# A fourth one-by-one row of the last head, split between SyncE and ScalarE

## The chip, the cores and the metric

The kernel runs on one NeuronCore of a Trainium2 chip. The metric is the device time of one execution in microseconds (us), taken as the median of several runs. TensorE, VectorE, ScalarE, GpSimd and SyncE are called PE, DVE, ACT, POOL and SP, as the profile does.

## The reference

The input is 128 graphs of 64 nodes with 128 features each. Four layers follow one another: graph attention, a product-key memory with causal attention, a graph convolution and a small feed-forward layer for selected nodes. The part around the change is the memory. For each node and each of eight heads, 16 rows of a keys table and the same 16 rows of a values table are picked, weighted by a softmax and summed:

```python
kv_scores, indices = _pk(x, Wq_pk, pk_keys)        # 16 rows for each node and head, with weights
offsets = jnp.arange(HEADS, dtype=indices.dtype) * NUM_KV
ind = indices + offsets[None, None, :, None]
k = jnp.einsum('bnhk,bnhkd->bnhd', kv_scores, keys_table[ind])
v = jnp.einsum('bnhk,bnhkd->bnhd', kv_scores, values_table[ind])
sim = jnp.einsum('bihd,bjhd->bhij', q, k)          # then causal softmax, times v, times Wo
```

## The kernel before

The nodes are cut into 64 tiles of 128 (two graphs each). The two tables lie side by side in memory, so one row of the joint table is 1 KB (128 key and 128 value features). The kernel is written without a planner: each engine has its own program, and semaphores order them. Each tile is a step of 24 turns, three for each of the eight heads. In a step on tile `t`, the memory rows of `t` are fetched and weighted, while the front layers of the next tile (`nxt`) and the back layers of the tile before (`prev`) are worked off in between, at turns fixed by the `T_...` numbers.

Rows reach the chip in two ways. POOL's `gathers` (line 428) issues one indirect DMA for each head and pick; one such gather brings the picked row of all 128 nodes into `rows`. It waits for `choice_ready` (the picks, written by DVE's `pair_weights` in two halves of four heads) and for `kv_done` of the head that used the same one of four slots. The last head (`SIDE_HEAD`, 7) is treated otherwise: its first `SIDE` = 3 picks are left out of POOL's list by `SIDE_GROUPS` (line 33), so POOL has 7 x 16 + 13 = 125 gathers in a tile. These three picks are fetched into `side` node by node, one 1 KB DMA each. SP issues picks 0 and 1 (`side_rows`, line 362: 256 DMAs, in groups of 32 whose addresses are loaded into registers first) and ACT issues pick 2 (`fetch_some`, line 793: 128 DMAs, eight in each of the 16 turns of `T_FETCHES`, line 338). Both wait until the addresses are there (`side_ready`, line 608 and following, one multiplication on DVE behind a transposition on PE) and until PE has used the single `side` buffer for the tile before (`side_done`).

ACT's program in a turn is: the `diagonals` of the next head (line 780: five or six copies of the identity scaled by a pick's weights, 16 for each head), then a copy or an exponential of the attention, then the fetches of `fetch_some` if the turn has any (line 892), then `copy_kv` at the last turn of a head, then work of `nxt` and `prev`. An instruction that waits for a semaphore holds up everything behind it on its engine.

PE's `weigh` (line 983) multiplies, for each pick, the diagonal matrix with the fetched rows and sums in PSUM. It waits for the diagonals, for the rows of a third of a head, and in the last third of head 7 also for all DMAs of SP (`sp_landed`) and ACT (`act_landed`). SP's program in a tile is: load the inputs of the tile after next, store the tile before, then `side_rows`.

Of the kernel before, what the change touches and what calls it, by code (L numbers as in the profile page):

```python
# [11 lines left out]
U8 = mybir.dt.uint8  # L12
I32 = mybir.dt.int32

P = 128
# [3 lines left out]
TOPK = 16  # L19
# [7 lines left out]
NG = len(ROW_GROUPS)  # L27

SIDE_HEAD = H - 1
SP_ROWS = 2  # L30
ACT_ROWS = 1
SIDE = SP_ROWS + ACT_ROWS
SIDE_GROUPS = ((SIDE, 8), (8, 12), (12, TOPK))
ROW_BYTES = 2 * D * 4
LOADED = 32
TURNS = H * NG
# [60 lines left out]
def build(nc, x, adj, gat_wT, gat_a, wq_pk, keysT, wq, table, wo, w_msg, w_upd, bias, wr, br, w1, b1, w2, b2, out):  # L97
    TILES = x.shape[0] // P
    ctx = ExitStack()
    with ctx:  # L100
# [236 lines left out]
        T_SIDE = 20  # L337
        T_FETCHES = (0, 1, 2, 4, 5, 6, 7, 8, 9, 10, 11, 12, 15, 16, 17, 18)

# [6 lines left out]

        def fetch(queue, kind, t, j, q0, q1, landed):

            _, picks = nc.values_load_multi_w_load_instructions(
                side_at[j:j + 1, t.p, q0:q1], engines=(kind,), min_val=0, max_val=(H * NKEY * NKEY - 1) * ROW_BYTES,  # L350
                skip_runtime_bounds_check_because="it is made of two keys' numbers and a head's")
            for q in range(q0, q1):
                queue.dma_start(side[q:q + 1, j, :].bitcast(U8),
                                table_bytes[bass.ds(picks[q - q0], ROW_BYTES)].unsqueeze(0)).then_inc(landed, 16)

        @block.sync
        def _(sp):
# [4 lines left out]
            def side_rows(t):  # L362
                sp.wait_ge(side_ready, t.n + 1)

                sp.wait_ge(side_done, t.n + 1)
                sp.sem_inc(side_go, 1)
                for j in range(SP_ROWS):
                    for q0 in range(0, P, LOADED):
                        fetch(sp, mybir.EngineType.SP, t, j, q0, q0 + LOADED, sp_landed)

# [394 lines left out]
        def _(act):  # L765
# [13 lines left out]

            def diagonals(t, h, group):  # L780
                if group == 0 and h % QUAD == 0:
                    act.wait_ge(choice_ready, t.n * 2 + h // QUAD + 1)
                j0, j1 = ROW_GROUPS[group]
                for j in range(j0, j1):
                    ins = A.activation(diag[:, h % 2, j, :], ident[:, :], ACT.Copy, scale=row_w[:, t.p, h, j:j + 1])  # L785
                if j1 == TOPK:
                    ins.then_inc(diag_ready, 1)

            def copy_kv(t, h):
                act.wait_ge(kv_done, t.n * H + h + 1 + SLOTS)  # L790
                A.copy(kv_sb[:, h % 4, :], ps_kv[h % 2][:, 0:2, :].rearrange("p a b -> p (a b)")).then_inc(kv_copied, 1)  # L791

            def fetch_some(t, n):
                if n == 0:
                    act.wait_ge(side_ready, t.n + 1)

                    act.wait_ge(side_done, t.n + 1)
                    act.sem_inc(side_go, 1)
                each = P * ACT_ROWS // len(T_FETCHES)
                j, q = divmod(n * each, P)  # L800
                fetch(act, mybir.EngineType.Activation, t, SP_ROWS + j, q, q + each, act_landed)

# [75 lines left out]
            def step(prev, t, nxt):  # L878
                for turn in range(TURNS):
                    h, group = divmod(turn, NG)  # L880

                    if h + 1 < H:
                        diagonals(t, h + 1, group)
                    elif nxt:
                        diagonals(nxt, 0, group)
                    of, k, part = pair_at(prev, t, turn)
                    if of:
# [3 lines left out]
                        if part == 3: copy_oT(of, k)  # L891
                    if turn in T_FETCHES: fetch_some(t, T_FETCHES.index(turn))
                    if group == NG - 1:
# [77 lines left out]
        def _(pe):  # L971
# [11 lines left out]
            def weigh(t, h, group):  # L983
# [9 lines left out]
                if j1 == TOPK and h == SIDE_HEAD:  # L993
                    pe.wait_ge(sp_landed, (t.n + 1) * (16 * P * SP_ROWS))
                    pe.wait_ge(act_landed, (t.n + 1) * (16 * P * ACT_ROWS))
                    for j in range(SIDE):
# [237 lines left out]
```

## Time and profile before

| | |
|---|---|
| median of 3 runs | 10129.47 us (10127.38 to 10130.54) |
| the profiled execution: its own time | 10131.02 us |
| the profiled execution: span from first to last instruction | 10129.3 us |
| POOL busy | 7600.7 us, 75% |
| PE busy | 6584.1 us, 65% |
| DVE busy | 4337.1 us, 43% |
| ACT busy | 3752.1 us, 37% |
| granted TensorE clock | 0.828 of full speed |

Busy time does not hold the time in which an engine's sequencer loads registers or issues DMAs. These issues stand in the trace as instructions of SPq, ACTq and POOLq, and the time that an engine's next instruction waited for them is put down to "issue". The rows on which the prediction rests stand in a section below.

### The profile page before, as it was taken

To read this page: it belongs to the slowest core of one execution; us is meant where nothing else is said; L and a number is where in the kernel's file an instruction comes from. 1 tells how busy PE (TensorE), PEld (TensorE's weight loads), DVE (VectorE), ACT (ScalarE), POOL (GpSimd) and SP (SyncE) were. 2 spreads that over 40 slices of the span, in tenths; PEclk is the share of its full clock that TensorE was granted. 3 is DMA by queue.
4 is the path that set the end of the run, shared out by engine and by line. 5 is a ranking of instruction groups with operands and counts; after the bars stand their busy time and mean duration, and the time that the engine had idled before them with its cause. 6 is when DMAs were issued, how large, how long until landed. Compare 5 with 4: busy or idle time off the path is not lost.

```text
span 10129.3 us, 152360 instructions
## 1 busy us (share of the span) xinstructions
PE 6584.1 (65%) x26240; PEld 5301.1 (52%) x26240; DVE 4337.1 (43%) x20554; ACT 3752.1 (37%) x12801; POOL 7600.7 (75%) x8017
## 2 busy tenths in 40 slices
PE   5666666666666666666666666666666666666666
PEld 4555555555555555555555555555555555555554
DVE  4434435344343443443534434344344453443432
ACT  3333333333333333333333333333333333333333
POOL 6777777777777777777777777777777777777776
PEclk7887888888888888888888888888888887888887
DMA  3333333333333333333333333333333333333333
GB/s 100 109 109 109 110 109 109 109 109 110 109 109 109 110 110 109 110 110 109 109 109 109 109 109 109 109 109 109 109 109 110 109 109 109 109 109 109 109 109 90
DMA packets 466302, 1099.17 MB, mean 109 GB/s; under 512 B 164608, under 2 KB 208768, under 8 KB 465152
## 3 DMA queue, kind: packets, MB, share of 16 engines
q0 software_dynamic: 384000, 1049.09, 36.1%
q1 hardware_dynamic: 64768, 30.30, 1.2%
q10 hardware_dynamic: 16384, 8.42, 0.3%
q14 instruction: 912, 7.47, 0.2%
q8 instruction: 238, 3.90, 0.2%
HBM read 1082.99 MB, written 4.19 MB: 107 GB/s over the span
## 4 chain that ended last, share of the span: by engine, by line
POOL 71%; issue 23%; PE 3%; DVE 1%; DMA 1%; POOLq 0%; ACT 0%; DVEq 0%; ACTq 0%
POOL rows L438 71%; PE ps_kv L975 2%; DMA rows<-in_table_dram,row_idx 1%; DVE hid_e L666 0%; PE ps_sim L975 0%; PE ps_c L975 0%; POOLq L434 0%; PE ps_hid L975 0%; PE ps_at L975 0%; DVE best_u L531 0%; DVE best_u L543 0%; POOLq L435 0%; DVE best L539 0%; DVE hid_g L667 0%; DVE pair_left L567 0%
## 5 line engine op out<-in xcount | busy, mean ns | idle before, releaser
L438 POOL DMA_INDIRECT rows<-in_table_dram,row_idx x8000 | 7596.7, 950 | 2484.0 <-issue 2469.0
L975 PE MATMUL ps_kv<-rows,diag 128*128 128x256 f32 x16000 | 5049.4, 478 | 2756.1 <-DMA rows<-in_table_dram,row_idx 2730.2
L975 PEld LDWEIGHTS ps_kv<-rows,diag 128*128 128x128 f32 x16000 | 3751.6, 242 | 3747.8 <-DMA rows<-in_table_dram,row_idx 1971.4
L785 ACT ACTIVATE diag<-ident,row_w 128x128 f32<-128x128 f32 x8192 | 2542.4, 390 | 319.1 <-issue 311.0
L470 DVE TENSOR_TENSOR at_sm<-ps_at,causal 128x256 f32<-128x256 f32 x256 | 108.7, 425 | 1553.6 <-PE ps_at L975 1553.6
L461 DVE SCALAR_TENSOR_TENSOR ln_c<-ln_r,ln_ve 128x1 f32<-128x1 f32 x256 | 56.6, 221 | 1526.7 <-ACT ln_r L772 1526.7
L791 ACT COPY kv_sb<-ps_kv 128x256 f32<-128x256 f32 x512 | 190.2, 371 | 1091.1 <-PE ps_kv L975 675.4
L812 ACT ACTIVATE at_p<-at_sm,at_negmax 128x128 f32<-128x128 f32 x512 | 201.3, 394 | 1025.5 <-DVE at_negmax L472 1025.2
L522 DVE MAX8 best<-ps_sim 128x8 f32<-128x128 f32 x1024 | 229.8, 284 | 353.3 <-PE ps_sim L975 350.5
L588 DVE TENSOR_TENSOR apart<-ps_pair,top_place 128x640 f32<-128x640 f32 (+1 forms) x256 | 355.4, 1388 | 13.8
L591 DVE TENSOR_REDUCE row_f<-apart 128x32 f32<-128x640 f32 (+1 forms) x256 | 354.9, 1386 | 8.8
L776 ACT COPY xnT<-ps_c 128x128 f32<-128x128 f32 x256 | 67.9, 265 | 751.4 <-issue 743.5
L975 PE MATMUL ps_sim<-keys_sb,qpT 128*128 128x256 f32 x1024 | 282.5, 399 | 87.0 <-ACT qpT L854 81.1
L807 ACT COPY kT_sb<-ps_at 128x256 f32<-128x256 f32 x256 | 94.5, 369 | 604.7 <-PE ps_at L1012 604.7
L975 PE MATMUL ps_c<-w_sb,hid_g 128*128 128x128 f32 x512 | 143.7, 430 | 259.5 <-DVE hid_g L667 259.5
L491 DVE SCALAR_TENSOR_TENSOR edge<-edge_raw 128x64 f32<-128x64 f32 x64 | 14.9, 233 | 656.9 <-ACT edge_raw L835 656.9
L624 DVE TENSOR_SCALAR deg_c<-ps_c 128x1 f32<-128x1 f32 x64 | 10.1, 158 | 666.5 <-PE ps_c L975 646.9
L531 DVE FIND_INDEX8 best_u<-best,ps_sim 128x8 uint32<-128x128 f32 x1024 | 278.8, 291 | 0.8
L526 DVE MATCH_REPLACE8 left<-best,ps_sim 128x128 f32<-128x128 f32 x1024 | 275.8, 281 | 0.0
L543 DVE FIND_INDEX8 best_u<-best,left 128x8 uint32<-128x128 f32 x1024 | 273.3, 286 | 0.0
L858 ACT ACTIVATE top_e<-top_d 128x64 f32<-128x64 f32 x128 | 32.8, 256 | 629.7 <-DVE top_d L578 623.2
L975 PE MATMUL ps_kv<-side,diag 128*128 128x256 f32 x384 | 143.0, 527 | 182.9 <-DMA rows<-in_table_dram,row_idx 182.9
(152 smaller groups left out, 6832.1 us busy)
## 6 DMA issues: line engine op xcount, KB each, us to landing
side<-in_table_dram SPq DMA_DIRECT2D x16384, 1.0 KB
side<-in_table_dram ACTq DMA_DIRECT2D x8192, 1.0 KB
rows<-in_table_dram,row_idx POOLq DMA_INDIRECT x8000, 2.8
x_in<-in_x_dram SPq DMA_DIRECT2D x64, 64.0 KB
out_dram<-out_sb SPq DMA_DIRECT2D x64, 64.0 KB, 1.8
adj_in<-in_adj_dram SPq DMA_DIRECT2D x64, 32.0 KB
wq_pk_sb<-in_wq_pk_dram SPq DMA_DIRECT2D x1, 512.0 KB, 4.3
keys_sb<-in_keysT_dram SPq DMA_DIRECT2D x2, 256.0 KB, 5.3
```

The costliest lines, as they stand in the source:

```text
L438: pool.indirect_dma_start(out=rows[:, slot, j, :], out_offset=None, in_=table, in_offset=bass.IndirectOffsetOnAxis(ap=row_idx[:, t.p, h, j ...
L470: then(V.tensor_tensor(at_sm[:, :, :], ps_at[:, 2:4, :], causal[:, :].unsqueeze(1).to_broadcast([P, 2, P]), ALU.add))
L522: mark(V.max(best[:, e, side, 0:8], ps_sim[q % 2][:, c, :]))
L526: mark(V.match_replace(left[:, c, :], best[:, e, side, 0:8], ps_sim[q % 2][:, c, :], NEG_TAKEN))
L531: ins = V.max_index(best_u[:, e, side, 0:8], best[:, e, side, 0:8], ps_sim[q % 2][:, c, :])
L543: mark(V.max_index(best_u[:, e, side, 8:16], best[:, e, side, 8:16], left[:, c, :]))
L588: then(V.tensor_tensor(apart[:, :, :, 0:n], ps_pair[:, QUAD:2 * QUAD, 0:n].unsqueeze(2).to_broadcast([P, QUAD, 8, n]), top_place[:, :, ks] ...
L591: mark(V.tensor_reduce(row_f[:, :, ks], apart[:, :, :, 0:n], AX.X, ALU.min, apply_absolute_value=True))
L785: ins = A.activation(diag[:, h % 2, j, :], ident[:, :], ACT.Copy, scale=row_w[:, t.p, h, j:j + 1])
L791: A.copy(kv_sb[:, h % 4, :], ps_kv[h % 2][:, 0:2, :].rearrange("p a b -> p (a b)")).then_inc(kv_copied, 1)
L812: ins = A.activation(at_p[:, b, :], at_sm[:, b, :], ACT.Exp, bias=at_negmax[:, b:b + 1], accum_out=at_sum[:, b:b + 1])
L975: return T.matmul(out, lhsT, rhs, start=start, stop=stop)
```

## The change

`SIDE` becomes 4. The 512 fetches of a tile are now given by two lists: SP issues picks 0 and 1 and nodes 0 to 63 of pick 3 (320 DMAs, ten groups of 32), ACT issues pick 2 and nodes 64 to 127 of pick 3 (192 DMAs, in groups of twelve with a rest of eight and a rest of four). `T_FETCHES` gets a seventeenth turn, 19. `fetch_some` is gone. `diagonals` now does ACT's fetches: in a fetching turn it first waits as before (only in the first one), loads the group's addresses, and then issues two DMAs behind each copy, and all that are left behind the turn's last one. So in these turns the attention's copies come behind all of the turn's fetches. POOL's list of head 7 starts at pick 4, which leaves 124 gathers in a tile. PE weighs four picks from `side` instead of three; the sum over 16 picks is the same.

```diff
-SP_ROWS = 2
-ACT_ROWS = 1
-SIDE = SP_ROWS + ACT_ROWS
+SIDE = 4
 SIDE_GROUPS = ((SIDE, 8), (8, 12), (12, TOPK))
-LOADED = 32
+SP_FETCHES = [(j, q, q + 32) for j in range(2) for q in range(0, P, 32)] + [(3, 0, 32), (3, 32, 64)]
+ACT_FETCHES = ([(2, q, q + 12) for q in range(0, 120, 12)] + [(2, 120, P)]
+               + [(3, q, q + 12) for q in range(64, 124, 12)] + [(3, 124, P)])
...
-        T_FETCHES = (0, 1, 2, 4, 5, 6, 7, 8, 9, 10, 11, 12, 15, 16, 17, 18)
+        T_FETCHES = (0, 1, 2, 4, 5, 6, 7, 8, 9, 10, 11, 12, 15, 16, 17, 18, 19)
...
-                for j in range(SP_ROWS):
-                    for q0 in range(0, P, LOADED):
-                        fetch(sp, mybir.EngineType.SP, t, j, q0, q0 + LOADED, sp_landed)
+                for j, q0, q1 in SP_FETCHES:
+                    picks = addresses(mybir.EngineType.SP, t, j, q0, q1)
+                    for q in range(q0, q1):
+                        fetch(sp, j, q, picks[q - q0]).then_inc(sp_landed, 16)
...
-            def diagonals(t, h, group):
+            def diagonals(t, h, group, between=None):
+
+                j0, j1 = ROW_GROUPS[group]
+                q = q1 = 0
+                if between:
+                    tf, n = between
+                    if n == 0:
+                        act.wait_ge(side_ready, tf.n + 1)
+
+                        act.wait_ge(side_done, tf.n + 1)
+                        act.sem_inc(side_go, 1)
+                    jf, q, q1 = ACT_FETCHES[n]
+                    q0, picks = q, addresses(mybir.EngineType.Activation, tf, jf, q, q1)
                 if group == 0 and h % QUAD == 0:
                     act.wait_ge(choice_ready, t.n * 2 + h // QUAD + 1)
-                j0, j1 = ROW_GROUPS[group]
                 for j in range(j0, j1):
                     ins = A.activation(diag[:, h % 2, j, :], ident[:, :], ACT.Copy, scale=row_w[:, t.p, h, j:j + 1])
-                if j1 == TOPK:
-                    ins.then_inc(diag_ready, 1)
+                    if j1 == TOPK and j == j1 - 1:
+                        ins.then_inc(diag_ready, 1)
+                    upto = q1 if j == j1 - 1 else min(q1, q + 2)
+                    for q in range(q, upto):
+                        fetch(act, jf, q, picks[q - q0]).then_inc(act_landed, 16)
+                    q = upto
...
-                        diagonals(t, h + 1, group)
+                        diagonals(t, h + 1, group, (t, T_FETCHES.index(turn)) if turn in T_FETCHES else None)
...
-                    if turn in T_FETCHES: fetch_some(t, T_FETCHES.index(turn))
```

## Rows read from the trace of the kernel before

**Rows 1.** The page: busy us of each engine, its share of the span, its instructions.

```profile
PE 6584.1 (65%) x26240; PEld 5301.1 (52%) x26240; DVE 4337.1 (43%) x20554; ACT 3752.1 (37%) x12801; POOL 7600.7 (75%) x8017
```

**Rows 2.** The page: the chain that ended last, shares of the span by engine.

```profile
POOL 71%; issue 23%; PE 3%; DVE 1%; DMA 1%; POOLq 0%; ACT 0%; DVEq 0%; ACTq 0%
```

**Rows 3.** The gathers' line: ns min/median/max, then what its idle time waited for.

```profile
L438 POOL DMA_INDIRECT rows<-in_table_dram,row_idx x8000: 942/946/1340, 49.9 to 10084.6; - x196
...
  issue: 2469.0, 7951
  PE ps_kv L975: 14.9, 49
...
DMA to landing us min/median/max: 2.6/2.8/4.8
```

**Rows 4.** Timeline of POOL (start us, duration us, instruction): first, middle and last gathers.

```profile
49.85 1.10 POOL L438 DMA_INDIRECT rows<-in_table_dram,row_idx  x1 [45.04 <-issue]
...
5054.04 0.94 POOL L438 DMA_INDIRECT rows<-in_table_dram,row_idx  x1 [0.30 <-issue]
...
5066.53 0.95 POOL L438 DMA_INDIRECT rows<-in_table_dram,row_idx  x1 [0.30 <-issue]
...
5072.78 0.94 POOL L438 DMA_INDIRECT rows<-in_table_dram,row_idx  x1 [0.30 <-issue]
...
5109.05 0.95 POOL L438 DMA_INDIRECT rows<-in_table_dram,row_idx  x1 [0.30 <-issue]
...
10084.56 0.95 POOL L438 DMA_INDIRECT rows<-in_table_dram,row_idx  x1 [0.30 <-issue]
```

**Rows 5.** Waits of all engines (total us, times, longest us): PE for the gathered rows.

```profile
PE ps_kv L975 <- DMA rows<-in_table_dram,row_idx: 2913.1, 1186, 5.6
```

**Rows 6.** Waits of SP's queue: for PE's products from `side`, for the output.

```profile
SPq L366 <- PE ps_kv L975: 2335.9, 63, 38.5
SPq L378 <- DVE out_sb L674: 985.2, 64, 81.9
```

**Rows 7.** Timeline of SP's issues: the first tile, one group, two groups, ten issues.

```profile
73.81 98.24 SPq L353 DMA_DIRECT2D side<-in_table_dram  x256
...
4915.29 10.37 SPq L353 DMA_DIRECT2D side<-in_table_dram  x32
...
4992.10 23.21 SPq L353 DMA_DIRECT2D side<-in_table_dram  x64
...
5077.79 3.12 SPq L353 DMA_DIRECT2D side<-in_table_dram  x10
```

**Rows 8.** Timeline of ACT: fetches behind a copy, and fetches while diagonal copies run.

```profile
5041.82 0.37 ACT L807 COPY kT_sb<-ps_at 128x256 f32<-128x256 f32 x1 [1.93 <-PE ps_at L1012]
5042.64 2.59 ACTq L353 DMA_DIRECT2D side<-in_table_dram  x8
...
5077.96 2.70 ACTq L353 DMA_DIRECT2D side<-in_table_dram  x8
...
5103.09 0.98 ACT L785 ACTIVATE diag<-ident,row_w 128x128 f32<-128x128 f32 x3
5103.92 0.45 ACTq L353 DMA_DIRECT2D side<-in_table_dram  x1
5103.98 0.68 ACT L785 ACTIVATE diag<-ident,row_w 128x128 f32<-128x128 f32 x2
5104.46 0.21 ACTq L353 DMA_DIRECT2D side<-in_table_dram  x1
```

**Rows 9.** The page: the diagonal copies on ACT, busy us and mean ns of one.

```profile
L785 ACT ACTIVATE diag<-ident,row_w 128x128 f32<-128x128 f32 x8192 | 2542.4, 390 | 319.1 <-issue 311.0
```

**Rows 10.** Timeline of DVE: the weights of a tile's first four heads are written.

```profile
5036.73 0.23 DVE L604 TENSOR_TENSOR row_w<-top_e,top_rsum 128x64 f32<-128x64 f32 x1
```

**Rows 11.** Timeline behind the last gather: PE's products from `side`, ACT's wait for DVE.

```profile
10087.39 2.93 PE L975 MATMUL ps_kv<-side,diag 128*128 128x256 f32 x6 [2.99 <-DMA rows<-in_table_dram,row_idx]
...
10095.41 0.40 ACT L812 ACTIVATE at_p<-at_sm,at_negmax 128x128 f32<-128x128 f32 x1 [1.78 <-DVE at_negmax L472]
```

More of the change, by code:

```diff
@@ L29 @@
 SIDE_HEAD = H - 1
-SP_ROWS = 2
-ACT_ROWS = 1
-SIDE = SP_ROWS + ACT_ROWS
+SIDE = 4
 SIDE_GROUPS = ((SIDE, 8), (8, 12), (12, TOPK))
 ROW_BYTES = 2 * D * 4
-LOADED = 32
+SP_FETCHES = [(j, q, q + 32) for j in range(2) for q in range(0, P, 32)] + [(3, 0, 32), (3, 32, 64)]
+ACT_FETCHES = ([(2, q, q + 12) for q in range(0, 120, 12)] + [(2, 120, P)]
+               + [(3, q, q + 12) for q in range(64, 124, 12)] + [(3, 124, P)])
+SP_ROWS = sum(q1 - q0 for _, q0, q1 in SP_FETCHES)
+ACT_ROWS = sum(q1 - q0 for _, q0, q1 in ACT_FETCHES)
+assert SP_ROWS + ACT_ROWS == SIDE * P
 TURNS = H * NG
@@ L345, in build, with addresses @@
         block = ctx.enter_context(nc.Block())
-        def fetch(queue, kind, t, j, q0, q1, landed):
+        def addresses(kind, t, j, q0, q1):
             _, picks = nc.values_load_multi_w_load_instructions(
@@ L351, in fetch @@
                 skip_runtime_bounds_check_because="it is made of two keys' numbers and a head's")
-            for q in range(q0, q1):
-                queue.dma_start(side[q:q + 1, j, :].bitcast(U8),
-                                table_bytes[bass.ds(picks[q - q0], ROW_BYTES)].unsqueeze(0)).then_inc(landed, 16)
+            return picks
+        def fetch(queue, j, q, at):
+            return queue.dma_start(side[q:q + 1, j, :].bitcast(U8), table_bytes[bass.ds(at, ROW_BYTES)].unsqueeze(0))
         @block.sync
@@ L791, in copy_kv @@
                 A.copy(kv_sb[:, h % 4, :], ps_kv[h % 2][:, 0:2, :].rearrange("p a b -> p (a b)")).then_inc(kv_copied, 1)
[L793 to L801, printed above, removed]
             def copy_kT(t, k):
@@ L993, in weigh @@
                 if j1 == TOPK and h == SIDE_HEAD:
-                    pe.wait_ge(sp_landed, (t.n + 1) * (16 * P * SP_ROWS))
-                    pe.wait_ge(act_landed, (t.n + 1) * (16 * P * ACT_ROWS))
+                    pe.wait_ge(sp_landed, (t.n + 1) * (16 * SP_ROWS))
+                    pe.wait_ge(act_landed, (t.n + 1) * (16 * ACT_ROWS))
                     for j in range(SIDE):
```

## The prediction

> **What bounds the kernel now.** I read the page's chain of work that ended last first: 71% of the span is POOL's gathers and 23% is "issue", so nearly the whole time is one engine working off one list [rows 2]. The busy table alone would mislead, since it shows POOL at 75% and PE at 65% [rows 1]. The gathers' own line tells what the other quarter of POOL is: 7951 of its 8000 gathers waited for nothing but their own issue, 2469.0 us in all, 0.31 us each, and the 49 that are put down to PE add 14.9 us, the same 0.30 us each, so these too are no real waits [rows 3]. The timeline gives the price of one gather in the sequence, which is its start to the next one's start: from 49.85 to 10084.56 us there are 7999 steps, 10034.71 / 7999 = 1.2545 us [rows 4]. A tile is 125 of them, 156.8 us. The three terms of the span are thus 50 us before the first gather, 10035 us of gathers, 45 us behind the last one's start.
>
> Everybody else waits for POOL. PE waited 2913.1 us for gathered rows, 45.5 us in each of 64 tiles [rows 5]. SP waited 2335.9 us for PE to be done with `side`, 37 us in each of 63 tiles, and 985.2 us for the output to store, 15 us in each of 64 [rows 6].
>
> **The change part by part.**
>
> *Removed: one gather in a tile.* POOL's list goes from 125 to 124 in each of 64 tiles. 64 x 1.2545 = 80.3 us. Nothing on POOL is added: its waits per head (`choice_ready`, `kv_done`) stay. A tile would take 124 x 1.2545 = 155.6 us, and everything below is held against that.
>
> *SP: 64 more fetches.* A group of 32 takes 10.37 us, and two groups with the address load between them 23.21 us, so the load takes 23.21 - 2 x 10.37 = 2.5 us and a group with its load 12.8 us [rows 7]. Ten groups: 128 us, where eight were 103 us. SP may start when PE has used `side` in the last turn of a step, and must have landed by the same turn of the next one, 155.6 us later. With 2.8 us for landing (that is the gathers' [rows 3]; the fetches' own is not shown) 155.6 - 128 - 2.8 = 25 us are left. The loads of inputs and the store, which stand behind the fetches on SP, slip by 26 us; each has a double buffer and about a tile's time. In the first tile, 256 fetches take 98.24 us from 73.81 us [rows 7], so 320 end near 198 us, while POOL's 124th gather starts at 49.85 + 123 x 1.2545 = 204 us. The cost is nothing, hidden by those 25 us; were the cover gone, each missing us would cost 64 us in all.
>
> *ACT: 64 more fetches, and all of them moved between the copies.* Eight fetches take 2.59 us, the first 0.45 us long and the others 0.21 us; from the first one's start to the second's it is 0.54 us (5103.92 to 5104.46), so the other six steps are (2.59 - 0.54 - 0.21) / 6 = 0.306 us. The load of eight addresses takes at most 0.82 us, from the copy's start at 5041.82 to the first fetch at 5042.64 [rows 8]. Between this and SP's 2.5 us for 32, twelve take about 1.1 us. A fetching turn before costs ACT's sequencer 0.82 + 2.59 = 3.4 us, sixteen of them 55 us. After: seventeen loads with a first fetch each (1.1 + 0.45) and 175 more fetches at 0.306, which is 26 + 54 = 80 us, 4.9 us for a full turn. So ACT's sequencer gets 25 us more in a tile.
>
> What the trace of before doesn't show is a fetch right behind a copy, again and again. There are 91 copies in the seventeen turns (five or six each). The nearest row from above is the first fetch behind a load, 0.45 instead of 0.21 us [rows 8]; if every pair of fetches paid this anew, 74 pairs x 0.24 = 18 us come on top, 43 us more in all and 6.0 us for a full turn. From below, the copies now run beneath the fetches. They take 0.98 / 3 = 0.33 us each in a row [rows 8], so up to 91 x 0.3 = 27 us of engine time is hidden, and ACT would be as fast as before (25 - 27, nearly nothing). I take 25 us: in the row that is nearest, fetches were issued while copies ran, the second of them in 0.21 us [rows 8]. A turn is 16 / 3 gathers, 6.7 us, so even 6.0 us fits in it.
>
> Behind the fetches on ACT now stand the attention's copies, which came ahead of them, and behind those `copy_kv`, the normalizations and the exponentials of the next tile's picks. PE waits for all of these. What hides it: PE's 45.5 us in a tile of waiting for rows [rows 5], and that POOL does not wait for PE at once. The picks of a tile's first four heads are written at 5036.73 us [rows 10], and POOL starts that tile at 5066.53 [rows 4], so ACT and DVE may lag by 29 us before POOL sees it; the lag for `kv_done` may be three heads, 48 gathers. Turns 4 to 12 are nine fetching turns in a row, where ACT may fall back by some us; turns 13, 14 and 20 to 23 have no fetches. The cost is nothing, unless ACT as a whole needs more than 155.6 us for a tile.
>
> The Trainium skill speaks against the split: "Perfetto Trace Analysis", section "DMA Instruction — HWDGE", says that one block which generates descriptors is shared by two issuing sequencers and locked for exclusive use. The trace differs, as far as whole issues go: ten issues of SP fitted into 3.12 us while ACT issued eight in 2.70 us of the same time [rows 7, 8], and at ACT's own lengths 10 x 0.21 + 0.45 + 7 x 0.21 = 4.0 us would not fit one behind the other; SP kept to (3.12 - 0.21) / 9 = 0.32 us from issue to issue, its pace in any group (10.37 / 32). By the rule the sum would be the second rival's, by the rows it stays.
>
> *PE and DVE.* One product of `side` more and one of `rows` less; in the middle PE waits for rows anyway. Behind the last gather the products of `side` grow from three to four: 2.93 / 3 = 1.0 us [rows 11], on the path once. The address multiplication and transposition are four wide instead of three, nothing.
>
> *Sum.* -80.3 + 1.0 = -79.3 us. The profiled execution took 10131.0 us, so 10051.7; the median of the runs is 1.5 us lower, so 10050. A start-up lag (ACT's diagonals of the first tile now stand behind its fetches, three turns of 5 us) is hidden by POOL's three heads of lead.
>
> **The rivals.**
>
> *ACT becomes the bound (slower).* Mechanism: an issue waits until the copies ahead of it are done, so that copies and fetches add up. A full turn would be 1.1 + 5.35 copies x (0.39 [rows 9] + 0.54 for a first fetch and its move) + 6.65 x 0.306 = 8.1 us, seventeen of them 138 us. The other 37 copies are 12 us, ACT's other work (3752.1 - 2542.4) / 64 = 19 us [rows 1, 9]: 169 us for a tile, with no wait for replies of PE and DVE counted. 64 x 169 + 93 (what lies outside the tiles: 10131 - 64 x 156.85) = about 10,900 us. It decides from (155.6 - 31) / 17 = 7.3 us for a fetching turn on, less with waits: the reply of DVE for a softmax alone took 1.78 us where nothing else ran [rows 11], four in a tile. My upper value, 6.0 us, gives 102 + 31 = 133 us and leaves 22 us for such replies. For it: every turn has them. Against it: the row with fetches running beside copies [rows 8]. Chance 0.07; a mild form (ACT at 156 to 157 us) ends within 0.2% of before, 0.02.
>
> *One issue at a time (slower).* If each issue of ACT held up SP by its length, SP's tile is 128 + 192 x 0.21 + 2.8 = 171 us: 64 x 171 + 93 = 11,040 us. The rows are against it; 0.02.
>
> *POOL's gathers get slower (no change).* More small transfers beside the gathers could stretch each one; at 80 / 7936 = 10 ns for each the gain is gone, 10,130 us. Against it: while SP was idle, ten gathers from 5054.04 to 5066.53 took 1.249 us each, and with SP and ACT issuing 29 from 5072.78 to 5109.05 took 1.251 us [rows 4]. 2 ns is the most that I see, and a third more fetches would give under 1 ns, 6 us. A full loss 0.02, half of it (10,090 us) 0.03.
>
> **How the numbers follow.** The forecast has 0.84: 10050 us, with 10043 to 10062 for it alone (a gather's mean moves by about 1 ns, 8 us; a little lag at the start or the end). The range goes on to 10072 for part of the third rival; what is left out above is under 0.15. Faster by over 0.2% (20 us, about what a measurement of this kernel can tell from no change): 0.84 and the half loss, 0.87. Within: 0.04. Slower: 0.07 + 0.02 = 0.09.
>
> **What the profile after would show.** Right: 7936 gathers, 1.254 us from start to start, nearly all waiting for issue only; POOL still over 90% of the chain together with issue; SP's two waits of now, 37 + 15 us in a tile [rows 6], down to some 25 us together; ACT's fetches in pairs between copies that do not stretch the pairs, 4.9 to 6 us for a turn; PE's wait for rows less than before. Wrong: gaps on POOL at a head's start with PE or DVE as releaser (ACT too long: look at the length of a fetching turn), PE waiting for `side` behind landed rows (SP too long), or a higher step from gather to gather.

## The result, and the profile after

The changed kernel took 10041.76 us, the median of four runs (10040.13 to 10045.56), where the kernel before took 10130.01 on the same chip: a ratio of 0.9914, interval 0.9897 to 0.9931. It is faster, and by 88 us where 79 were predicted, so the time lies 1.2 us below the low end of the range, 10043. (One of five executions of e4, below, took 19542 us at a granted clock of 0.509, where the others had 0.815 to 0.817; it hardly moves the median of the five.) The bulk of the gain is the predicted one, POOL's shorter list: the page's busy line looks as before but for ACT (37% to 43%), and in its chain of work that ended last POOL and its issue have 97% of the span where they had 94% [rows 2].

```profile
PE 6471.1 (64%) x26240; PEld 5267.5 (52%) x26240; DVE 4336.8 (43%) x20554; ACT 4294.8 (43%) x12801; POOL 7529.4 (75%) x7953
...
POOL 73%; issue 24%; PE 2%; DVE 1%; DMA 1%; POOLq 0%; ACT 0%; DVEq 0%; ACTq 0%
```

The gathers' own line (ns least, median, most; then what POOL waited for, who waited for the gathers, and landing) answers to [rows 3]: 64 gathers fewer, again waiting for nothing but their issue.

```profile
L443 POOL DMA_INDIRECT rows<-in_table_dram,row_idx x7936: 942/946/1252, 48.9 to 9993.4; - x199
...
  issue: 2454.0, 7903
  PE ps_kv L984: 10.1, 33
...
  PE ps_kv L984: 2230.9, 861
...
DMA to landing us min/median/max: 2.7/2.8/4.9
```

From the first start at 48.9 to the last at 9993.4 us there are 7935 steps of 1.2532 us each, where the prediction put in 1.2545. These 1.25 ns, times 7935, are 10 of the 11.6 us between the predicted 10051.7 us of the profiled execution and its 10040.13. The rest is a first gather that started 1.0 us earlier (it varies from 48.5 to 51.3 us over the kernels below) and the 1.0 us behind the last gather that did not come. The longest gather is 1252 ns where it was 1340. The waits of all engines (total us, times, longest us) and those of SP's queue show the rest of the machine; they answer to [rows 5] and [rows 6].

```profile
PE ps_kv L984 <- DMA rows<-in_table_dram,row_idx: 2230.9, 861, 6.2
ACT diag L801 <- issue: 2168.4, 5378, 7.0
...
PEld ps_kv L984 <- ACT diag L801: 877.5, 199, 10.0
...
PE ps_kv L984 <- ACT diag L801: 647.8, 126, 9.6
```

```profile
SPq L370 <- PE ps_kv L984: 1529.8, 63, 27.6
SPq L383 <- DVE out_sb L679: 65.1, 1, 65.1
```

PE now waits for a diagonal in 126 places for 648 us, where before had 7 us in 13 places:

```profile
PE ps_kv L975 <- ACT diag L785: 7.1, 13, 2.7
```

This is ACT's lag, taken out of PE's wait for rows (2913.1 to 2230.9 us), and POOL sees nothing of it. SP's two waits are down from 37 + 15 to 24 us in a tile. Here is one fetching turn on ACT's timeline (start us, duration us, instruction):

```profile
4991.13 0.40 ACT L801 ACTIVATE diag<-ident,row_w 128x128 f32<-128x128 f32 x1 [0.77 <-issue]
4991.21 0.75 ACTq L358 DMA_DIRECT2D side<-in_table_dram  x2
4992.00 0.40 ACT L801 ACTIVATE diag<-ident,row_w 128x128 f32<-128x128 f32 x1 [0.47 <-issue]
4992.08 0.52 ACTq L358 DMA_DIRECT2D side<-in_table_dram  x2
4992.64 0.40 ACT L801 ACTIVATE diag<-ident,row_w 128x128 f32<-128x128 f32 x1 [0.24 <-issue]
...
4996.39 0.40 ACT L801 ACTIVATE diag<-ident,row_w 128x128 f32<-128x128 f32 x1 [1.43 <-issue]
```

Each pair of fetches is issued while the copy ahead of it runs: pair and copy together take 0.64 us (0.87 for the first pair behind a load), the copy alone 0.40 and the pair 0.52. The turn takes 5.26 us from its first copy to the next turn's.

**Where the 91.2 us of span went** (10129.3 to 10038.1 us, the profiled executions). A normal step from gather to gather takes 1.25 us (the median is 1.251 in both traces). A step of more than 1.3 us is called long here, and so is its gather. I sorted all steps of both traces:

| | before | after | difference, us |
|---|---|---|---|
| gathers | 8000 | 7936 | 64 x 1.25 = -80.0 |
| long ones | 220 | 139 | |
| what the long ones take over 1.25 us each | 30.2 us | 19.1 us | -11.1 |
| the same of all other steps | 5.7 us | 6.6 us | +0.9 |
| first gather's start | 49.85 us | 48.9 us | -1.0 |
| behind the last gather's start | 44.7 us | 44.7 us | 0 |

So the removed gathers brought just what one gather's normal step is worth, and another 11 us came from gathers that were not removed. The experiments below ask what makes a gather long.

### The profile page after: what moved, and what is told of

Read it like the earlier page. It is cut to its first block, busy times and chain, and to the rows that moved or that the text cites. A ratio compares the mean times of both kernels' runs of the same rounds, so it can differ in the third digit from the quotient of the medians.

```text
span 10038.1 us, 168841 instructions
## 1 busy us (share of the span) xinstructions
PE 6471.1 (64%) x26240; PEld 5267.5 (52%) x26240; DVE 4336.8 (43%) x20554; ACT 4294.8 (43%) x12801; POOL 7529.4 (75%) x7953
## 4 chain that ended last, share of the span: by engine, by line
POOL 73%; issue 24%; PE 2%; DVE 1%; DMA 1%; POOLq 0%; ACT 0%; DVEq 0%; ACTq 0%
POOL rows L443 73%; PE ps_kv L984 1%; DMA rows<-in_table_dram,row_idx 1%; DVE hid_e L671 0%; POOLq L439 0%; PE ps_c L984 0%; PE ps_sim L984 0%; POOLq L440 0%; PE ps_hid L984 0%; DVE best_u L536 0%; DVE best_u L548 0%; PE ps_at L984 0%; DVE best L544 0%; DVE hid_g L672 0%; DVE pair_left L572 0%
## 5 line engine op out<-in xcount | busy, mean ns | idle before, releaser
L984 PE MATMUL ps_kv<-rows,diag 128*128 128x256 f32 x15872 | 4975.3, 475 | 2871.2 <-DMA rows<-in_table_dram,row_idx 2165.5
L984 PEld LDWEIGHTS ps_kv<-rows,diag 128*128 128x128 f32 x15872 | 3708.8, 242 | 3805.2 <-DMA rows<-in_table_dram,row_idx 1762.6
L801 ACT ACTIVATE diag<-ident,row_w 128x128 f32<-128x128 f32 x8192 | 3047.8, 399 | 2193.1 <-issue 2168.4
L832 ACT COPY at_oT_sb<-ps_at 128x256 f32<-128x256 f32 x256 | 95.4, 372 | 652.2 <-PE ps_at L984 548.6
L984 PEld LDWEIGHTS ps_c<-w_sb,hid_g 128*128 128x128 f32 x512 | 116.9, 318 | 367.4 <-DVE hid_g L672 367.4
L671 DVE RECIPROCAL hid_e<-hid_e 128x256 f32<-128x256 f32 x128 | 223.4, 1746 | 0.8 <-ACT hid_e L886 0.8
L544 DVE MAX8 best<-left 128x8 f32<-128x128 f32 x1024 | 218.5, 276 | 0.0
```

Source lines behind the costliest of these rows:

```text
L544: mark(V.max(best[:, e, side, 8:16], left[:, c, :]))
L671: then(V.reciprocal(hid_e[:, cs, :], hid_e[:, cs, :]))
L984: return T.matmul(out, lhsT, rhs, start=start, stop=stop)
```

## What makes a gather long

In before, 86 of the 220 start while DVE runs the division of the attention weights, `at_pn` (line 477), 12.2 us of the 30.2. The other lines that were running then are the sums of pairs (line 556: 41 gathers, 6.8 us), two products of the hidden layer (`hid_a` 35, 3.9; `hid_g` 27, 4.4), and a few smaller ones. Nearly all of them have two inputs, both in SBUF. Here is one, in before: DVE's division first, then POOL's gathers, the second of which is long. The next gather starts at 5054.04 us [rows 4], 1.40 us behind it.

```profile
5052.49 0.43 DVE L477 TENSOR_TENSOR at_pn<-at_p,at_rsum 128x256 f32<-128x256 f32 x1
...
5051.39 0.95 POOL L438 DMA_INDIRECT rows<-in_table_dram,row_idx  x1 [0.30 <-issue]
5052.64 1.09 POOL L438 DMA_INDIRECT rows<-in_table_dram,row_idx  x1 [0.30 <-issue]
```

After the change the same division comes at another moment between the gathers. Here it starts 0.39 us after a gather did, and neither that gather nor the next is long:

```profile
5044.80 0.42 DVE L482 TENSOR_TENSOR at_pn<-at_p,at_rsum 128x256 f32<-128x256 f32 x1
...
5044.41 0.95 POOL L443 DMA_INDIRECT rows<-in_table_dram,row_idx  x1 [0.30 <-issue]
5045.66 0.94 POOL L443 DMA_INDIRECT rows<-in_table_dram,row_idx  x1 [0.30 <-issue]
```

For each of the 256 divisions of a trace I took its start less that of a gather next to it, and that gather's step. A long gather starts on time, takes longer, and so makes the next one late. At a division this happens only when the division started up to 0.3 us ahead of the gather:

| the division starts | before: cases, mean step ns | after | division with one input in PSUM (e3, below) |
|---|---|---|---|
| 300 to 200 ns ahead of the gather | 26, 1309 | 15, 1316 | 32, 1251 |
| 200 to 100 ns ahead | 53, 1392 | 15, 1399 | 52, 1251 |
| 100 to 0 ns ahead | 21, 1412 | 15, 1403 | 19, 1250 |
| 0 to 400 ns behind its start | 45, 1251 | 90, 1250 | 46, 1251 |

The gather waits for the division's end. In before 92 of the 100 gathers in the first three rows are longer than usual, and each of them ends 0.81 to 0.82 us behind the division's end, however far ahead that began; an undisturbed gather ends 0.946 us behind its own start. In six of the other eight the division began less than 0.045 us ahead. There the gather is as usual, and the division is the one that takes longer, 0.46 to 0.50 us instead of 0.425. One of the six, in before, DVE and then POOL:

```profile
6816.20 0.50 DVE L477 TENSOR_TENSOR at_pn<-at_p,at_rsum 128x256 f32<-128x256 f32 x1
...
6816.24 0.95 POOL L438 DMA_INDIRECT rows<-in_table_dram,row_idx  x1 [0.31 <-issue]
```

In before 100 of the 256 divisions fell into the window of 0.3 us, in after 45. Spread evenly over the 1.25 us of a step they would be some 61 (an estimate, 256 x 0.3 / 1.25), so before stood above an even spread and the change below it. The theory: ACT's new order (the attention's copies and exponentials behind the turn's fetches) shifts DVE's division against POOL's beat, and this, not the removed gathers, is the better part of the other 11 us: what the long gathers at the division take too long falls from 12.2 to 5.4 us, 6.8 of the 11.1. The other 4.3 are at the sums of pairs (6.8 to 4.9), the two products (8.3 to 6.0) and smaller ones; why these moved is not shown. The rivals: a gather costs less because fewer of them stand in the DMA queues; or the copies' interleaving matters; or the long gathers come from something else that happens at those moments.

**The same kernel once more, and its two halves apart.** Beside the next four kernels before took 10129.47 us.

> The changed kernel once more, beside the others on one chip. Theory (long gathers): a gather that starts while VectorE runs an operation with two SBUF inputs waits for its end, and the new order on ScalarE moves the softmax's division away from the gathers' starts. It expects 10038 to 10046 us and 130 to 150 gathers with a step over 1.3 us, where the kernel before had 220. Rival (chance of one run): the number of long gathers differs from run to run by tens, and the time is nearer to 10050.

10039.67 us, ratio 0.9913 (0.9899 to 0.9926), and 146 long gathers, 33 of them at the division: the result repeats, 89.8 us.

The first half has the fetches of the change, ACT's new order included, but POOL's list is as before:

```diff
+GATHER_GROUPS = ((SIDE - 1, 8), (8, 12), (12, TOPK))
...
-                    for group, (j0, j1) in enumerate(pool_groups(h)):
+                    for group, (j0, j1) in enumerate(GATHER_GROUPS if h == SIDE_HEAD else ROW_GROUPS):
...
```

> All 512 fetches in the new order on ScalarE and SyncE, PE takes four rows from the side buffer, but POOL still makes 125 gathers in a tile (the row gathered twice is not used). Theory (ScalarE's order moves VectorE's division away): 8000 gathers, some 140 of them long, about 10 us less than before, 10120 us. Rival (the shorter list shifts the gathers against VectorE): 220 long ones and 10130 us. Second rival (the fetches slow the gathers): over 10135 us.

10122.57 us, 6.9 below before (ratio 0.9994, 0.9985 to 1.0003: the interval holds 1, so the time alone does not tell it from no change). Its trace has 141 long gathers, 35 of them at the division: with no gather removed, the new order alone brings down the long ones, as the theory has it. Its normal step is still 1.251 us, as in before, after and e2, so the length of the list does not change what a gather costs.

The second half takes the gather off POOL's list in the kernel before, and nothing else; pick 3 of the last head is then missing from the sum:

```diff
-SIDE_GROUPS = ((SIDE, 8), (8, 12), (12, TOPK))
+SIDE_GROUPS = ((SIDE + 1, 8), (8, 12), (12, TOPK))
```

> The kernel before with 124 gathers in a tile: pick 3 of the last head is neither gathered nor fetched, and its term is left out of the sum; ScalarE and SyncE as before. Theory (ScalarE's order): 64 x 1.2505 = 80 us less and as many long gathers as before, about 215, so 10050 us. Rival (the shorter list): about 140 long ones and 10040 us.

10046.96 us, 82.5 below before; 186 long gathers, 79 at the division. The theory had expected some 215 and its rival 140; the count lies between, nearer to the theory, and at the division it is nearly before's. The removed gathers are worth the predicted 80, with some 3 us more from the fewer long ones, and the halves add up: 6.9 + 82.5 = 89.4 against 89.8.

The last of the four asks whether the interleaving is needed. All of a turn's fetches stand behind its last copy:

```diff
-                    upto = q1 if j == j1 - 1 else min(q1, q + 2)
+                    upto = q1 if j == j1 - 1 else q
```

> The changed kernel with a turn's fetches all behind its copies instead of two behind each. Theory (POOL sets the time, ScalarE only shifts VectorE's phase): within 10 us of the changed kernel, 10040 to 10052 us, the number of long gathers somewhere between 130 and 220. Rival (the spreading between the copies is what lets ScalarE keep up): ScalarE's turn longer by its copies, 1.6 us x 17 = 27 us in a tile, gaps on POOL at heads' starts, over 10130 us.

10041.7 us, 0.9912 (0.9899 to 0.9926), the same as the change. It has 163 long gathers, 47 at the division. Placing the fetches between the copies brings nothing in this kernel. What e1 and e5 share is that a turn's fetches stand ahead of the attention's copies; e2 lacks it and keeps 79 long gathers at the division. A kernel with the added fetches behind the attention's copies was not run, so that this order is what shifts the division rests on these three and on the count of divisions in the window of 0.3 us: 100, 113 and 103 of 256 with ACT's old order (before, e2, e3), and 43 to 72 with the new one (the change, its repetition, e1, e4, e5, e6).

**Taking the cause away.** If the division holds up gathers because both its inputs are in SBUF, one input in PSUM must end it, wherever the division falls. The exponentials are written into the PSUM bank that the scores leave free:

```diff
-        at_p = sb("at_p", [P, 2, P])
...
+        at_p = ps_at[:, 0:2, :]
```

First in the kernel before, then in the changed one; before took 10129.07 us.

> The kernel before with the softmax's unnormalized weights in PSUM, so that VectorE's division (at_pn) has one SBUF input instead of two. Same work everywhere. Theory (two SBUF inputs hold up a gather's start): the 86 long gathers at this division are gone, 12 us less, 10117 us. Rival (any VectorE operation at a gather's start does it, or the phase alone): the division goes on to make long gathers, 10130 us.

10117.49 us, 11.6 less than before (0.999, 0.9981 to 0.9999). Of the 220 long gathers 115 are left and none at a division; the table's last column shows 103 divisions in the same window without a long gather. The timeline has a division 0.16 us ahead of a gather that is not long:

```profile
5047.43 0.42 DVE L477 TENSOR_TENSOR at_pn<-ps_at,at_rsum 128x256 f32<-128x256 f32 x1
...
5046.33 0.95 POOL L438 DMA_INDIRECT rows<-in_table_dram,row_idx  x1 [0.30 <-issue]
5047.59 0.94 POOL L438 DMA_INDIRECT rows<-in_table_dram,row_idx  x1 [0.30 <-issue]
```

> The same edit in the changed kernel. Theory: the 33 to 36 long gathers at the division are gone, 5 us less than the changed kernel, 10035 us. Rival: no difference, 10040 us.

10037.82 us (0.991, 0.9895 to 0.9925), some 2 to 4 below the change (5 were expected), with 105 long gathers, none at a division; the 36 that the change had left there were worth 5.4 us.

Then, on top of this edit, the same for the hidden layer's second product, the convolution's sum and the output, whose intermediate results also go through PSUM (the product's lines are shown):

```diff
-                    then(V.reciprocal(hid_e[:, cs, :], hid_e[:, cs, :]))
-                    V.tensor_tensor(hid_g[:, cs, :], hid[:, cs, :], hid_e[:, cs, :], ALU.mult).then_inc(gelu_ready, 1)
+                    then(V.reciprocal(ps_hid[:, cs, :], hid_e[:, cs, :]))
+                    V.tensor_tensor(hid_g[:, cs, :], hid[:, cs, :], ps_hid[:, cs, :], ALU.mult).then_inc(gelu_ready, 1)
...
```

> The changed kernel with the division's input and four more of VectorE's operands in PSUM (the reciprocal of the GELU's denominator, the output's sum, the node sum), so that five operations have one SBUF input. Theory: their long gathers are gone (36 + 21 + 9 + 4, some 10 us), 10030 us. Rival: long gathers move to other operations and the time stays within 3 us of the changed kernel.

10030.89 us (10030.21 to 10032.12), ratio 0.9903 (0.9888 to 0.9919), 9 to 11 below the change as expected; 76 long gathers, none at the division, that product or the output. The gathers' lines in the table of groups (total busy us, mean ns of one, idle time ahead) show it without any sorting, first of this kernel and then of the change: the same list, and each gather 1 ns shorter.

```profile
L443 POOL DMA_INDIRECT rows<-in_table_dram,row_idx x7936 | 7517.5, 947 | 2465.4 <-issue 2447.7 <-PE ps_kv L984 17.7
```

```profile
L443 POOL DMA_INDIRECT rows<-in_table_dram,row_idx x7936 | 7525.4, 948 | 2464.1 <-issue 2454.0 <-PE ps_kv L984 10.1
```

The Trainium skill has a rule that bears on this: "SBUF — State Buffer", section "Who interferes with whom", says that a VectorE instruction with two SBUF inputs contends with a GpSimd instruction that reads SBUF, and that the order of issue decides who blocks. The trace agrees: a gather reads `row_idx`, it waits for the division's end when DVE was first, the division is the longer one when the gather was nearly as early, and e3 removes the wait by removing one SBUF input. The page also infers that such an operation does not hold up the generation of descriptors by GpSimd. The trace does not speak against that: a division that starts behind a gather's start leaves its step at 1.25 us, so only the gather's beginning can be held up, by up to 0.25 us. That it is the reading of `row_idx` which waits there is likely, but no run shows it apart.

## Where ACT becomes the bound

The prediction's first rival was that ACT needs more than a tile's time. The change stays on the near side of that, so its price and its deciding point were tested with a fifth row fetched one by one: POOL has 123 gathers in a tile, 154.1 us, and ACT more fetches.

```diff
-SIDE = 4
+SIDE = 5
...
+SP_FETCHES = [(j, q, q + 32) for j in range(2) for q in range(0, P, 32)] + [(3, q, q + 32) for q in range(0, 96, 32)]
+ACT_FETCHES = [(j, q, q + 16) for j in (2, 4) for q in range(0, P, 16)] + [(3, 96, 112), (3, 112, 128)]
...
+        T_FETCHES = (0, 1, 2, 4, 5, 6, 7, 8, 9, 10, 11, 12, 15, 16, 17, 18, 19, 20)
```

> A fifth row of the last head node by node: SyncE 352 fetches in eleven groups (140 us of a tile), ScalarE 288 in eighteen turns of sixteen, POOL 123 gathers (154.2 us). A fetching turn of ScalarE is 1.3 for the load, 0.9 for the first pair and copy and 14 more fetches at 0.32, 6.7 us; eighteen of them, the other copies (8 us) and its other work (19 us) are 148 us, before any wait for a reply. Theory (POOL still sets the time, as the waits are hidden): 80 us less than the changed kernel, 9960 us. Rival (ScalarE becomes the bound, as its waits for replies come on top): a tile of 160 to 170 us, 10330 to 10970 us, gaps on POOL at heads' starts.

10338.42 us, ratio 1.0207 (1.0192 to 1.0223), as the rival has it. The chain changes hands, and POOL waits for the choice of rows at the start of nearly every tile:

```profile
ACTq 46%; DVE 18%; issue 16%; PE 10%; ACT 9%; SPq 1%; DMA 0%; POOL 0%; DVEq 0%; POOLq 0%
...
POOL rows L442 <- DVE row_w L608: 374.9, 58, 8.7
```

A tile takes 160 us. So ACT can become the bound, with the gaps on POOL at the heads' starts that the prediction named; the change's ACT work is not long enough for it. That copies and fetches add up, as the rival's mechanism had it, is not what happens: a pair behind a copy takes 0.64 us here as in the change. Next, how much fewer fetches on ACT give POOL back the lead (both leave out the fetches that ACT then has no turn for):

```diff
-ACT_FETCHES = [(j, q, q + 16) for j in (2, 4) for q in range(0, P, 16)] + [(3, 96, 112), (3, 112, 128)]
+ACT_FETCHES = [(j, q, q + 14) for j in (2, 4) for q in range(0, 112, 14)]
```

> The fifth row as before, with 123 gathers in a tile and SyncE's 352 fetches, but ScalarE issues only 224 of its 288 fetches, in sixteen turns of fourteen: the rows of 16 nodes for picks 2 and 4, and of 32 for pick 3, are left out and stay zero. Theory (ScalarE's issues alone set the time with five rows): sixteen turns of 1.2 + 0.9 + 12 x 0.32 = 5.9 us are 95 us where eighteen of 6.7 were 121, so POOL sets the time again, 9955 to 9965 us. Rival (SyncE's eleven groups or PE's five products are the bound): above 10200 us as with all fetches.

10452.91 us, 1.0323 (1.0306 to 1.034): slower still, with 64 fetches fewer; the time is the rival's, above 10200, but the cause is neither SP nor PE. The line that loads a group's addresses into ACT's registers (ns least, median, most) tells why. In order: e7 with 16 addresses, e8 with 14, e9 (next) with 12.

```profile
L351 ACTq TENSOR_LOAD <-side_at x1152: 1175/1197/1379, 71.7 to 10284.9; - x192
```

```profile
L350 ACTq TENSOR_LOAD <-side_at x1024: 1385/2466/3490, 73.1 to 10383.2; - x171
```

```profile
L350 ACTq TENSOR_LOAD <-side_at x1152: 941/962/1215, 73.1 to 9906.3; - x192
```

Every second load of e8 takes 3.2 us instead of 1.4: a group of 14 addresses begins at a multiple of 56 bytes, and the slow ones are all those that begin 8 bytes behind a multiple of 16 (eight of the sixteen, in every tile). The same kernel with groups of 12, all of them at multiples of 16 bytes, in 18 turns:

```diff
-ACT_FETCHES = [(j, q, q + 14) for j in (2, 4) for q in range(0, 112, 14)]
+ACT_FETCHES = [(j, q, q + 12) for j in (2, 4) for q in range(0, 108, 12)]
```

> Five rows and 123 gathers once more, with ScalarE issuing 216 of its 288 fetches in eighteen turns of twelve (20 nodes of picks 2 and 4 and 32 of pick 3 are left out and stay zero). In the run with turns of fourteen every second address load took 3.2 us instead of 1.4; there the group began 56 bytes behind a multiple of 112, here each group begins at a multiple of 48 bytes. Theory (a load whose start is not a multiple of 16 bytes is slow, and ScalarE's time alone sets the end with five rows): loads of 0.96 us, fetching turns of 5 us, POOL sets the time, 9955 to 9970 us. Rival (something else of the fifth row is the bound, SyncE or PE): above 10200 us again.

9965.24 us, 0.984 (0.9824 to 0.9857), as expected: POOL is the bound again, a tile takes 154.2 us. (Its groups are also two fetches shorter than e8's, so e9 does not say how much of the gain is the loads' alone.) Now with all five rows again, one of ACT's groups given to SP and turn 20 without fetches, so that ACT has one fetching turn fewer than in e7:

```diff
+SP_FETCHES = ([(j, q, q + 32) for j in range(2) for q in range(0, P, 32)] + [(3, q, q + 32) for q in range(0, 96, 32)]
+              + [(3, 96, 112)])
+ACT_FETCHES = [(j, q, q + 16) for j in (2, 4) for q in range(0, P, 16)] + [(3, 112, 128)]
```

> Five whole rows with one group of sixteen moved from ScalarE to SyncE: SyncE 368 fetches (140.4 + 6.4 us), ScalarE 272 in seventeen turns. Theory (ScalarE's time sets a tile of 160.4 us with eighteen turns, one turn is 6.6 us): 153.8 us for ScalarE, 154.2 for POOL, 150 for SyncE with its landing, so 9965 to 10010 us. Rival (waits for replies grow with the other engines' waits): a tile stays near 158 us, 10200 us.

10353.15 us, 1.022 (1.0203 to 1.0237): no gain at all from a whole turn's fetches, and a tile still takes 160 us, where the theory expected 9965 to 10010 us in all and the rival 10200. A sum of ACT's work, as the prediction had made it, can't explain that. Nor was there anything to be had from the gathers, which e11 showed beside it (e10 with e6's operands in PSUM):

> The same with VectorE's five operands in PSUM. Theory: the long gathers at these operations are gone where POOL sets the time, 5 to 10 us less than without; where ScalarE sets it, no difference.

10356.58 us: where POOL is not the bound, shorter gathers are worth nothing.

**A path instead of a sum.** Read the chain of e10 through one tile (start us, duration us, what):

```profile
5011.30 0.29 ACTq L358
5013.50 0.89 ACT at_p L822 x4
5015.04 1.88 DVE apart L593
5016.94 1.97 DVE row_f L596
5019.66 2.70 PE ps_kv L984 x6
5023.70 5.63 PE ps_kv L984 x26
5032.35 1.20 ACTq L352
...
5113.69 0.37 ACT kv_sb L811
5116.04 1.10 DVE best_u L536 x4
...
5138.46 0.42 DVE hid_g L672
5140.38 0.26 ACT top_e L868
5140.64 0.94 ACTq L352
...
5174.64 0.89 ACT at_p L822 x4
```

The chain leaves ACT at 5014.4, with the attention's exponentials that stand behind the fetches of turn 19, for DVE's choice and PE's products, and comes back with the first address load of the next tile at 5032.4: 18 us. Then it is ACT's turns 0 to 11 up to 5114.1, 82 us. Behind the copy of turn 11 it is DVE's work until the exponential of turn 14 at 5140.4, 26 us, and then ACT's turns 15 to 19 up to the same exponentials, which end at 5175.5, 35 us. Together 161, where the mean tile takes 160. The fetches of turns 12 and 20 stand beside the path. This says which turns to relieve:

```diff
-        T_FETCHES = (0, 1, 2, 4, 5, 6, 7, 8, 9, 10, 11, 12, 15, 16, 17, 18, 19)
+        T_FETCHES = (0, 1, 2, 4, 5, 6, 7, 8, 10, 11, 12, 15, 16, 17, 18, 19, 20)
```

> e10_five_rows_272 again (five rows of the last head one by one, ACT with 17 groups of 16, nothing left out), but the turn without fetches is turn 9 and turn 20 has fetches. Theory (read from the chain of e10 and e7): a tile's time there is one path that runs through ACT's fetching turns 0 to 11, leaves ACT for 27 us of DVE's work until the exponential of turn 14, runs through ACT's turns 15 to 19, and leaves it again for 21 us of DVE and PE before PE is done with the side rows. Fetches in turns 12 and 20 stand beside the path, those in turn 9 on it. A turn with 16 fetches takes 6.9 us, one without about 1.9, so a tile loses 5 us, from 160.4 to 155.4: 10353 - 64 x 5 = about 10030 us (9990 to 10070). Rival: what counts is the sum of ACT's work or the number of its fetches, which is the same as in e10: 10353 us again, within 15.

10139.8 us: 213 less than e10 with the same fetches in as many turns, so the sum is refuted and the path stands. The size was expected higher (some 320 us, and 9990 to 10070 in all). From the load of turn 8 to that of turn 10 it is 9.8 us on the mean, where e10's two turns took 13.4, so 3.6 us are gained in a tile and not 5: a turn without fetches still takes 3 us. Then the groups were sized by the path: 12 in eight of the sixteen fetching turns on it, 24 in turn 12, and 8 in turn 14, which had none:

```diff
+ACT_SIZES = ((2, (16,) + (12,) * 8 + (16,)), (4, (16, 24, 8) + (16,) * 5))
...
+        T_FETCHES = (0, 1, 2, 4, 5, 6, 7, 8, 9, 10, 11, 12, 14, 15, 16, 17, 18, 19, 20)
```

> Five rows, the same 272 fetches on ACT and 368 on SP, nothing left out, but the groups are sized by where they stand: 12 in eight of the turns on the path, 16 in the others, 24 in turn 12, 8 in turn 14 (which had none), 16 in turn 20. All groups start at multiples of 16 bytes. Theory: a group of 12 takes 5.3 us where one of 16 takes 6.9, so the path of 160.4 us loses 8 x 1.6 = 13 us and gains about 1 to 3 by turns 12 and 14; at 149 us it lies below POOL's 123 x 1.2525 = 154.1 us, POOL is the bound again, and the time is 7872 x 1.2525 + 95 = 9955, as e9's 9965: 9950 to 9985 us. Rival (ACT's sum): 19 groups instead of 17 with as many fetches are no less work for ACT, 10350 us or more.

9978.52 us, 0.9852 (0.9836 to 0.9869), with nothing left out and as many fetches on ACT as in e10, which took 375 us more. POOL waits for DVE no longer. With e6's operands in PSUM:

> e13_five_rows_sized with the VectorE operands of e6_more_in_psum in PSUM (division, products of the hidden layer, convolution, output). Where POOL is the bound, the change from after to e6 was 9 to 11 us: about 10 us below e13, 9940 to 9975. If e13 is not bound by POOL, no gain, as e11 showed beside e10.

9967.54 us, 0.9843 (0.9827 to 0.9859), 11 less than e13, as POOL's bound wants: 73 long gathers, where e13 has 177. This is the fastest kernel that leaves nothing out. POOL still waits for nothing but its issue, but the chain that ended last runs along SP, whose 368 fetches with their loads take 147 us of a tile's 154:

```profile
SPq 70%; issue 17%; ACTq 4%; PE 3%; DMA 3%; DVE 2%; ACT 1%; POOL 1%; POOLq 0%; DVEq 0%
```

and 61 us follow its last gather's start, where the change has 45. Eight fetches were moved back to ACT's turn 20:

```diff
+              + [(3, 96, 104)])
...
+ACT_FETCHES = [(j, sum(sizes[:i]), sum(sizes[:i + 1])) for j, sizes in ACT_SIZES for i in range(len(sizes))] + [(3, 104, 128)]
```

> e14_five_rows_sized_psum with eight fetches moved from SP (368 to 360 in a tile) to ACT (272 to 280, in turn 20, which then has 24). Nothing is left out. e14's chain runs through SP's issues in 70% of the span, and its last gather is followed by 61 us where after's is followed by 45. Theory: SP's tile in e14 (about 148 us of fetches and loads, 2.8 us of landing, PE's products) is as long as POOL's 154.1 us, so that SP ends some 15 us late; eight fetches less take 3.3 us off a tile of SP, POOL alone is the bound, the tail falls back to about 46 us: 9952 us (9945 to 9961). Rival: the tail is PE's or ACT's lag and not SP's, and ACT has more to do: 9967 us or more, as e14.

9989.2 us beside 10145.1 of before on that chip, a ratio of 0.9845 (0.9829 to 0.9861): the same as e14. That chip's gathers were some 3 ns longer throughout, so only the ratio compares. SP is out of the chain, and the tail is 55 instead of 61 us, not the expected 46:

```profile
POOL 31%; ACTq 28%; issue 20%; DVE 7%; PE 6%; ACT 5%; SPq 2%; DMA 1%; POOLq 0%; DVEq 0%
```

ACT's fetches have taken SP's place. Neither expectation was met in full; how the last 10 us of the tail divide between ACT and PE was not followed further.

## Where the prediction was right, and the step that failed

- **What bounds the kernel: right.** POOL's list of gathers, before and after; the removed 64 were worth 80.0 us by the normal step, predicted 80.3; e2's 82.5 hold some fewer long gathers besides.
- **The step that failed: what a gather's mean does.** The prediction took 1.2545 us over from before and gave its mean 1 ns, 8 us, of play to either side. The mean holds 220 long gathers, whose number hangs on where DVE's two-input operations fall between POOL's starts. The change moves the attention's exponential, and with it the division, behind ACT's fetches; the prediction listed that move and followed it to PE, but not to DVE and from there to POOL. The mean fell by 1.25 ns, to 1.2532 us: the long gathers took 11 us less in the profiled execution, 6.8 of it at the division, and the new order alone was worth -6.9 us in e1. That the move went this way was luck, for nothing in the prediction said which side of an even spread the divisions would come to. The rival "gathers get slower" looked at the same term and only for a loss. The rows in hand had the hint: the gathers' longest was 1340 ns beside a median of 946 [rows 3].
- **SP's 64 more fetches cost nothing: right.** The 320 of one tile took 125.5 us, predicted 128, and SP waits 24 us for `side` in a tile, where 25 were to be left.

```profile
4872.25 125.48 SPq L358 DMA_DIRECT2D side<-in_table_dram  x320
```

- **ACT's price: right in size.** A fetching turn took 5.3 us where nothing held it, predicted 4.9 and at most 6.0; twelve addresses loaded in 0.96 us, predicted 1.1. The copies run under the fetches as the nearest row had said. PE's waits for a diagonal are the predicted lag, hidden by its wait for rows.
- **ACT's deciding point: wrong, without harm.** The prediction set it at 7.3 us for a turn, from a sum of ACT's work, "less with waits". With the 44 us that e10's path spends off ACT, 4.9 for turn 3 and 0.9 for the exponentials of turn 19, sixteen turns have 155.6 - 44 - 4.9 - 0.9 = 106 us, 6.6 each, and 6.5 beside the 154.1 us of 123 gathers. The 6.9 of e7 and e10 are beyond that while below 7.3. By this estimate the change's 5.3 leave some 20 us of margin in a tile.
- **One issue at a time: rejected, as the rows of before had it.** SP's 320 issues went at their usual pace beside ACT's 192, 0.39 us each with their loads (125.5 / 320) as before (100.0 / 256); the Trainium skill's rule in "Perfetto Trace Analysis", section "DMA Instruction — HWDGE", on a shared, locked block shows in none of these times.
- **The tail: +1.0 predicted, none seen** (44.7 us in both). The tail alone moves by 2 us: e3, with before's three products of `side`, has 42.6 us, and e1, with four, has 42.6 too. So one trace of each does not tell 1 us.

## What to carry to other kernels

Where one engine's list sets the time, its mean step is not a constant: look at the longest steps, ask which instruction of another engine runs when they start, and treat any move of that instruction as part of the change's price. Where an engine that issues for others comes near the bound, follow the chain through one tile rather than summing its work: fetches moved from a turn on the path to one beside it were worth 213 us with the sum unchanged.

## What the runs showed of the hardware

- An indirect DMA issued by POOL that starts while DVE is in a division with two SBUF inputs waits for the division's end: it ends 0.82 us behind that, where an undisturbed one takes 0.946 us in all (92 of 100 in before). A division that began less than 0.045 us ahead takes 0.46 to 0.50 us instead of 0.425, and the DMA its usual time. With one input in PSUM none of 103 DMAs was held up, nor was one when the division began second.
- Loading DMA addresses from SBUF into ACT's registers took 0.96 us for 12 words and 1.20 for 16; for 14 it took 1.4 us from a multiple of 16 bytes and 3.2 us from 8 bytes behind one.
